# A graph layer with a mixer and experts on one core: normalised rows and their transposed form are kept in device memory between the sort and the gather

**Profiler page.** One profiled execution on the slowest core, in us unless ns is written; L12 is line 12 of the kernel. 1 busy time (PEld: TensorE's weight loads), 2 busy tenths in 40 slices (PEclk: granted clock), 3 DMA queues, 4 the chain that ended last, 5 costly groups with the idle time before them and its releaser, 6 DMA issues.

```text
span 3172.6 us, 38348 instructions
## 1 busy us (share of the span) xinstructions
PE 2452.0 (77%) x10265; PEld 1816.7 (57%) x10265; DVE 2038.8 (64%) x4693; ACT 1316.0 (41%) x2998; POOL 2184.4 (69%) x2105
## 2 busy tenths in 40 slices
PE   6787866677777788787787787886876865799997
PEld 2666655454444455564554554664654544688887
DVE  7989989455555656757657657657657546665522
ACT  3343331354444343343444344444443431455543
POOL 0566657777777777777777777777777774566653
PEclk9666665698998798898898898888988976799999
DMA  3111140554545345445444454453454347566552
GB/s 116 39 40 40 33 109 16 103 126 117 126 113 126 104 118 130 118 117 131 118 119 125 117 122 117 121 127 114 117 124 116 105 132 255 147 138 138 121 103 43
DMA packets 420776, 352.02 MB, mean 111 GB/s; under 512 B 252838, under 2 KB 362092, under 8 KB 420460
## 3 DMA queue, kind: packets, MB, share of 16 engines
q0 software_dynamic: 105664, 244.72, 29.5%
q1 hardware_dynamic: 306428, 97.05, 13.9%
q10 hardware_dynamic: 8496, 8.09, 0.7%
HBM read 284.10 MB, written 59.99 MB: 108 GB/s over the span
## 4 chain that ended last, share of the span: by engine, by line
POOL 25%; PE 24%; issue 11%; DVE 11%; DMA 9%; DVEq 1%; ACT 0%; POOLq 0%; SPq 0%; ACTq 0%
POOL rows L819 23%; PE ps L1025 6%; PE ps L1099 5%; DMA rows<-support,t_dst 5%; DVE R L1705 4%; DMA out<-y_w,zt 3%; PE ps L1215 3%; PE ps L1203 3%; POOL out L861 1%; PE ps L1059 1%; PE ps L1071 1%; PE ps L1042 1%; PE ps L1091 1%; PE ps L1072 1%; DVE xnT L1765 1%
## 5 line engine op out<-in xcount | busy, mean ns | idle before, releaser
L819 POOL DMA_INDIRECT rows<-support,t_dst x1624 | 1580.0, 973 | 494.9 <-issue 466.3
L1025 PE MATMUL ps<-rows,hot 128*128 128x256 f32 x3248 | 923.9, 434 | 387.6 <-DMA rows<-support,t_dst 237.5
L1705 DVE TENSOR_TENSOR R<-R,ps 128x256 f32 x1624 | 682.4, 420 | 695.2 <-PE ps L1025 490.9
L1025 PEld LDWEIGHTS ps<-rows,hot 128*128 128x128 f32 x3248 | 668.5, 216 | 626.5 <-DMA rows<-support,t_dst 327.8
L1365 ACT ACTIVATE hot<-is_low,t_w 128x128 f32<-128x128 bf16 x1624 | 691.0, 514 | 182.9 <-DVE is_low L1690 107.0
L793 POOL DMA_INDIRECT slots<-rec,st_pos x224 | 317.2, 1416 | 246.5 <-ACT rec L1278 94.5
L861 POOL DMA_INDIRECT out<-y_w,zt x105 | 166.3, 1584 | 167.4 <-DMA out<-y_w,zt 85.6
L966 PE MATMUL ps<-spread,piece 128*128 128x64 bf16 x1568 | 198.2, 302 | 106.4 <-DVE spread L1601 106.4
L966 PEld LDWEIGHTS ps<-spread,piece 128*128 128x128 bf16 x1568 | 189.9, 146 | 119.9 <-issue 74.3
L1215 PE MATMUL ps<-w_all,h_t 128*128 x840 | 196.4, 387 | 1.5 <-DVE y_w L2045 1.3
L1203 PE MATMUL ps<-zt_t,w_sel 128*128 128x256 f32 (+1 forms) x912 | 195.1, 368 | 1.8 <-issue 1.0
(11 more groups left out here) (298 smaller groups left out, 2960.7 us busy)
## 6 DMA issues: line engine op xcount, KB each, us to landing
rows<-support,t_dst POOLq DMA_INDIRECT x1624, 2.8
zt<-routed SPq DMA_DIRECT2D x48, 268.0 KB, 3.1
xa<-in_x SPq DMA_DIRECT2D x24, 512.0 KB
w_all<-in_L_ffn_W SPq DMA_DIRECT2D x16, 512.0 KB, 9.9
R<-zeros SPq DMA_DIRECT2D x1, 6400.0 KB, 29.3
xin<-in_x SPq DMA_DIRECT2D x12, 512.0 KB
support<-sup_sb ACTq DMA_DIRECT2D x12, 512.0 KB, 3.0
xf<-in_x SPq DMA_DIRECT2D x12, 512.0 KB
```

What stands on the lines that cost most here:

```text
L819: pool.indirect_dma_start(out=rows[h][:, j, :], out_offset=None, in_=support, in_offset=bass.IndirectOffsetOnAxis(ap=t_dst[a][:, col:col + ...
L1025: last = pe.matmul(ps[q][:, t * D:(t + 1) * D], lhsT=hot[o][:, q * 2 + t, :], rhs=rows[h][:, q * 2 + t, :], start=True, stop=True)
L1705: dve.tensor_tensor(out=there, in0=there, in1=ps[q][:, t * D:(t + 1) * D], op=ALU.add).then_inc(carried, 1)
```

**Timings so far.**

| | before |
|---|---|
| median of 3 runs | 3174.22 us |
| profiled execution, and its span | 3174.3 us, 3172.6 us |
| busy: PE, DVE, ACT, POOL | 2452.0, 2038.8, 1316.0, 2184.4 us |
| DMA issues of `xa<-in_x` | 24 of 512 KB |
| chain of waits, largest share | POOL rows L819, 23% |
| granted clock of TensorE, mean | 0.845 |

**Reference program.**

```python
xn = _layernorm(x)
# graph part: support = xn @ weight; agg = segment_sum(w[:, None] * support[src], dst)
#             relu(agg + bias + xn)
# mixer part: q, k, v = xn @ Wq + bq, ...; phi(t) = where(t > 0, t + 1, exp(t))
#             kv, k_sum over all rows (8 heads of 32); out = (q_phi kv) / (q_phi . k_sum + 1e-6)
#             h = LN(xn + out @ Wo + bo); LN(h + relu(h @ W1 + b1) @ W2 + b2), FF = 1024
x = x + gnn(xn, src, dst, edge_weight, weight, bias) + mix(xn)
x = x + moe(_layernorm(x))   # top 2 of 8 experts, 256 -> 512 -> 256, gelu
```

**Change tried.** In the sort, the sync engine stores each normalised group (`xnr`, rows) and its transposed form (`xnt`) to device memory. In the gather, the transposed form is loaded for keys (two buffers) and for queries (one), and the rows for the residual; `widen_keys`, `widen`, `turn_keys` and the copies out of PSUM that went with them are gone, and so is the store of `xnb` (rows plus the graph bias). `R` starts from the graph bias instead of zero, and the tail reads `xnr`. Of a group's pieces, the query is a step later but ahead of that step's edge products, the transposes of `h1` are ahead of them too, the hidden layer's 8 chunks lie in steps 8, 9 and 10 as 2, 3 and 3 instead of 4 and 4 in steps 9 and 10, and the last normalisation of a group is at step 20 instead of 17, its store at 21 instead of 18. Declarations of tiles and semaphores are left out below.

```diff
@@ -89,6 +89,7 @@
 KV_LAST = (NB - 1) * 5 // 6
 BEGIN = KV_LAST + 2
 EVERY = 12
+CHUNKS = {8: range(0, 2), 9: range(2, 5), 10: range(5, FC)}
 LOADED = BEGIN + FULL * EVERY + 12
 assert BEGIN + FULL * EVERY + 16 < STEPS_G
 
@@ -209,7 +210,8 @@
             W1, b1, W2, b2, ln1_g, ln1_b, ln2_g, ln2_b, gamma, beta, Wr, br, eW1, eb1, eW2, eb2, out):
     support = nc.dram_tensor("support", (NB * P, D), F32).ap()
     slots = nc.dram_tensor("slots", (NSLOT + STREAMS * DUMP, RECW), BF16).ap()
-    xnb = nc.dram_tensor("xnb", (NB * P, D), F32).ap()
+    xnr = nc.dram_tensor("xnr", (NB * P, D), F32).ap()
+    xnt = nc.dram_tensor("xnt", ((FULL + 1) * P, KC * GB * P), F32).ap()
     resid = nc.dram_tensor("resid", (NB * P, D), F32).ap()
     routed = nc.dram_tensor("routed", (E * CAP + PT, ZW), F32).ap()
 
@@ -324,12 +324,13 @@
         is_low = [alloc(early, f"is_low{h}", [P, P, HALF], BF16) for h in range(2)]
         iota_x = alloc(early, "iota_x", [P, P, HALF], BF16)
         nought = alloc(early, "nought", [P, 2 * (P + 4)])
-        apart = alloc(early, "apart", [P, 432 - E * HC])
-        xa = alloc(early, "xa", [P, GB, D])
+        apart = alloc(early, "apart", [P, 432 - E * HC + 160])
+        qT = alloc(early, "qT", [P, KC, GB * P])
         xf = alloc(early, "xf", [P, GB, D])
         xn = alloc(early, "xn", [P, GB, D])
-        xb2 = alloc(early, "xb2", [P, GB, D])
+        kT1 = alloc(early, "kT1", [P, KC, GB * P])
         xnT = alloc(early, "xnT", [P, KC, GB * P])
+        kT = (xnT, kT1)
         qneg = alloc(early, "qneg", [P, KC, GB * P])
         qphi = alloc(early, "qphi", [P, KC, GB * P])
         attnT = xnT
@@ -586,16 +583,30 @@
             with nc.allow_non_contiguous_dma(reason="bias columns, a few kilobytes"):
                 sp.dma_start(bq_col[:, :], bq.rearrange("(c p) -> p c", p=P)).then_inc(mixw_in, 16)
                 sp.dma_start(b1_col[:, :], b1.rearrange("(c p) -> p c", p=P)).then_inc(mixw_in, 16)
+            def keep_rows(g, nb):
+                sp.dma_start(xnr[ds(g * (GB * P), nb * P), :].rearrange("(t p) d -> p t d", p=P),
+                             xn1[:, 0:nb, :]).then_inc(xnr_stored, 16)
+
+            def keep_turned(g):
+                sp.wait_ge(trc_done, g + 1)
+                sp.dma_start(xnt[ds(g * P, P), :], xnT1[:, :, :].rearrange("p c n -> p (c n)")).then_inc(xnt_stored, 16)
+
             with sp.Fori(1, FULL) as g:
                 sp.wait_ge(xn_done, g)
                 load_x(xin, g, GB, x_in)
+                keep_rows(g - 1, GB)
+                keep_turned(g - 1)
             sp.wait_ge(xn_done, FULL)
             load_x(xin, FULL, 1, x_in)
+            keep_rows(FULL - 1, GB)
+            keep_turned(FULL - 1)
+            sp.wait_ge(xn_done, FULL + 1)
+            keep_rows(FULL, 1)
+            keep_turned(FULL)
             sp.wait_ge(op_done, KEPT)
             sp.wait_ge(oh_read, NQ + KEPT)
-            sp.wait_ge(z_ready, 1)
-            sp.dma_start(R[:, :, :].rearrange("p a d -> p (a d)").bitcast(BF16).rearrange("p (a w) -> p a w", w=ZEROS),
-                         zeros[:, None, :].to_broadcast([P, (NB + 1) * D * 2 // ZEROS, ZEROS])).then_inc(r_zero, 16)
+            sp.wait_ge(mixw_in, 16 * MIXW_DMAS)
+            sp.dma_start(R[:, :, :], row_b[:, 6:7, :].to_broadcast([P, NB + 1, D])).then_inc(r_zero, 16)
 
 
             for s in range(STREAMS):
@@ -612,9 +623,17 @@
 
             sp.dma_start(raws[0][:, 0:FIRST, :], table[:, 0:FIRST, :]).then_inc(first_in, 16)
             load_slots(0)
-            load_x(xa, 0, GB, xa_in)
+            sp.wait_ge(xnt_stored, STORES)
+            sp.wait_ge(xnr_stored, STORES)
+
+            def load_turned(to, g, done):
+                T = blocks(g) * P
+                sp.dma_start(to[:, :, 0:T], xnt[g * P:(g + 1) * P, :].rearrange("p (c n) -> p c n", c=KC)[:, :, 0:T]).then_inc(done, 16)
+
+            load_turned(kT[0], 0, kt_in[0])
+            load_turned(kT[1], 1, kt_in[1])
             load_slots(1)
-            load_x(xf, 0, GB, xf_in)
+            load_turned(qT, 0, qt_in)
             with nc.allow_non_contiguous_dma(reason="bias columns, a few kilobytes"):
                 for e in range(E):
                     sp.dma_start(b1_cols[:, e, :], eb1[e, :].rearrange("(f p) -> p f", p=P)).then_inc(cols_in, 16)
@@ -622,6 +641,9 @@
             def load_rows(to, a, g, done):
                 row = g * (GB * P)
                 sp.dma_start(to[:, 0:blocks(g), :], a[row:row + blocks(g) * P, :].rearrange("(t p) d -> p t d", p=P)).then_inc(done, 16)
+
+            load_rows(xn, xnr, 0, xn_in)
+            load_x(xf, 0, GB, xf_in)
 
             def load_expert(e):
                 for n, (w, chunks) in enumerate(((eW1, KC), (eW2, HC))):
@@ -630,11 +652,10 @@
 
             def first_tail_loads():
                 sp.wait_ge(ff2_done, FULL + 1)
-                sp.wait_ge(xnb_stored, STORES)
                 sp.wait_ge(resid_stored, 16 * FULL)
                 for g in range(3):
                     if g < 2:
-                        load_rows(xb[g], xnb, g, xb_in[g])
+                        load_rows(xb[g], xnr, g, xb_in[g])
                     load_rows(y[g], resid, g, y_in[g])
                 for k, a in enumerate((gamma, beta)):
                     sp.dma_start(lrow_b[:, k, :], a.partition_broadcast(P)).then_inc(late_in, 16)
@@ -652,23 +673,19 @@
             for s in range(STEPS_G + 2):
                 for b in kv_at(s):
                     g = b // GB + 1
-                    if b % GB == 0 and g <= FULL:
-                        sp.wait_ge(kxn_done, g)
-                        load_x(xa, g, blocks(g), xa_in)
-                    if b % GB == 0 and g == FULL + 1:
-                        sp.wait_ge(kxn_done, g)
-                        load_x(xa, 0, GB, xa_in)
+                    if b % GB == 0 and 2 <= g <= FULL:
+                        sp.wait_ge(kv_done, (g - 1) * GB)
+                        load_turned(kT[g % 2], g, kt_in[g % 2])
                 if s % WIN == 2 and s // WIN + 2 < NWIN:
                     load_slots(s // WIN + 2)
                 for g in range(FULL + 1):
-                    if local(g, s) == -1:
-                        row = g * (GB * P)
-                        sp.wait_ge(xnb_ready, g + 1)
-                        sp.dma_start(xnb[row:row + blocks(g) * P, :].rearrange("(t p) d -> p t d", p=P),
-                                     xb2[:, 0:blocks(g), :]).then_inc(xnb_stored, 16)
-                        if g < FULL:
-                            load_x(xa, g + 1, blocks(g + 1), xa_in)
-                    if local(g, s) == 18 and g < FULL:
+                    if local(g, s) == 2 and g < FULL:
+                        sp.wait_ge(q_done, g + 1)
+                        load_turned(qT, g + 1, qt_in)
+                    if local(g, s) == 7 and g < FULL:
+                        sp.wait_ge(var1_done, g + 1)
+                        load_rows(xn, xnr, g + 1, xn_in)
+                    if local(g, s) == 21 and g < FULL:
                         store_resid(g)
                         load_x(xf, g + 1, blocks(g + 1), xf_in)
                 if s == LOADED + 1:
@@ -687,7 +704,7 @@
 
             def load_xb(g):
                 if g <= FULL:
-                    load_rows(xb[g % 2], xnb, g, xb_in[g % 2])
+                    load_rows(xb[g % 2], xnr, g, xb_in[g % 2])
 
             def load_y(g):
                 if g <= FULL:
@@ -1026,20 +1043,14 @@
                                          start=True, stop=True)
                     last.then_inc(summed, 1)
 
-            def turn_keys(g):
-                pe.wait_ge(kxn_done, g + 1)
-                if g:
-                    pe.wait_ge(ktrc_done, g)
-                transposes(blocks(g), xn, (4, 5), ktr_done)
-
             def key_value(b):
                 g, j = b // GB, b % GB
-                pe.wait_ge(ktrc_done, g + 1)
+                pe.wait_ge(kt_in[g % 2], (g // 2 + 1) * 16)
                 if b:
                     pe.wait_ge(kraw_done, b)
                     pe.wait_ge(v_read, b)
                 for c in range(KC):
-                    last = pe.matmul(ps[6][:, :], lhsT=xnT[:, c, j * P:(j + 1) * P], rhs=wkv_sb[:, c, :],
+                    last = pe.matmul(ps[6][:, :], lhsT=kT[g % 2][:, c, j * P:(j + 1) * P], rhs=wkv_sb[:, c, :],
                                      start=(c == 0), stop=(c == KC - 1))
                 last.then_inc(kv_done, 1)
 
@@ -1053,10 +1064,12 @@
 
             def query(n, nb):
                 T = nb * P
-                pe.wait_ge(trc2_done, n + 1)
+                pe.wait_ge(qt_in, n * 16 + 16)
+                if n:
+                    pe.wait_ge(relu_done, n * FC)
                 for hh in range(KC):
                     for c in range(KC):
-                        last = pe.matmul(ps[4 + hh][:, 0:T], lhsT=wq_sb[:, c, hh * P:(hh + 1) * P], rhs=xnT[:, c, 0:T],
+                        last = pe.matmul(ps[4 + hh][:, 0:T], lhsT=wq_sb[:, c, hh * P:(hh + 1) * P], rhs=qT[:, c, 0:T],
```

(86 more changed lines are left out.)

**After the run.** About level: a run takes 0.22% more time than it did.

The changed kernel takes 3181.63 us (median of 14 runs, 3177.74 to 3184.93) against 3174.58 us of the kernel before (14 runs, 3169.98 to 3179.71). The ratio is 1.0022, with a 95% interval of 1.0014 to 1.0030: slower by about 7 us, where 24 us less was forecast. The profiled execution of the changed kernel has a span of 3183.3 us, 10.7 us more than before; at 3185.0 us it took longer than any of the 14 runs, so the profile shows somewhat more than the 7 us.

The account below looks back on a forecast made before the run. The prediction took GpSimd's gathers, one every 1.25 us, as the bound of the gather stage. It summed 3174 - 20 (waits) - 4 (long gathers) - 1 (copies) to about 3149 us and predicted 3150, range 3132 to 3171.

Parts of the forecast that it names:

- What set the pace: In the gather, GpSimd's indirect DMAs follow each other every 1.25 us, 0.95 busy and 0.30 of issue, whatever other engines do.
- Waits of 28.6 us that would nearly go: In the gather, GpSimd waits 28.6 us for something other than issue, 21.6 mid-gather for TensorE; 20 us would come back.
- Long gathers: In the gather, some 16 us of gathers lasting over 0.95 us, their cause seemingly untouched by the change; 4 us gained.
- the 45 us above the floor: 1624 gathers take 2075 us, against 2030 at 1.25 us each; only those 45 us can come back.
- Stores in the sort: 26 added stores of about 512 KB, each landing in 3.0 us, tiles needed only a pair of batches later; nothing counted.
- The rival of the forecast: In the sort, stores delay the scatters, 3.0 us for each of 26: 78 us against 25 gained, about 3227 us; slower 0.07.
- The 1 us for two small copies less: In the sort, two small copies less per group were to gain 1 us.
- 39 groups of loads against 24: Loads of the gather stay alike: 39 groups against 24 of x, with 13 stores less.
- The tail: After the gather, the tail was to keep its work, with no gain or loss counted.

**Why the prediction was wrong.**

**What set the pace: right.** The forecast took GpSimd's gathers, one every 1.25 us, as the bound of the middle stage. They are, and this is the main cause of the missing gain: with three quarters of the feed-forward contraction (588 TensorE matmuls) left out, the kernel before took 3176.95 us against 3174.14, and its gather stage 2074.4 us against 2073.7.

**Waits of 28.6 us that would nearly go, 20 us of gain: wrong, and the step that failed.** The forecast subtracted the idle time labelled "issue" (466.3 us) from all idle time ahead of the gathers (494.9 us) and took the rest for waiting. There were 93 pauses put down to TensorE, 28.3 us in all, 0.304 us each, and 1530 pauses with nothing waited for, 0.305 us each; the other 0.3 us is one pause put down to VectorE. Every gather has that pause. The changed kernel has 495.4 us of it. The gain of this term was 0, and all of the removed work was off the path.

**Long gathers, 16 us that the change doesn't touch, 4 us of gain: wrong in size and in cause.** The forecast took gathers that last longer than 0.95 us to be 16 of the 45 us above the floor, of a cause that the change leaves alone. The time above the median was 44.6 us before. Nearly all of it is VectorE's: an instruction that reads two tiles in SBUF, begun before the gather and still running 0.13 us after the gather's start, holds the gather up until it ends (206 of 208 cases). The change moves such instructions in time, and this is the main cause of the 7 us lost that the runs show. The removed work took 9.0 us of held-up gathers along. But the steps of the rest moved, and the additions of a bias to `h1` and to `xn` (`h<-h,row_b` and `xn<-xn,row_b`, 1.22 us each) now hold up gathers by 10.3 and 6.3 us in place of 3.9 and 0.8, the first of them because it starts 0.09 to 0.10 us ahead of a gather in 10 of 13 groups. In all it is 49.3 against 44.6 us. With `is_low` (the comparison that VectorE makes once in each of the 203 steps) and the long additions cut to a sliver in both kernels, before took 3141.04 and after 3138.40 us, their gather stages 2040.7 and 2040.3 us: the whole difference between them is gone. With the new steps put into the kernel before alone, the addition to `h1` held gathers up by 10.9 us, against 3.9 without them.

**Stores in the sort, nothing counted: right.** The first gather starts at 577.6 us, before at 577.8. The stores land in 4.6 and 5.4 us, not 3.0, and nobody waits for them. The rival of the forecast, 3227 us by stores on the scatters' path, didn't occur. The 1 us for two small copies less doesn't show either, as the 0.2 us is no more than noise. For the gather stage the forecast counted 39 groups of loads against 24; the 24 are the full groups alone, and like for like it is 39 against 26. Nothing in the result hangs on it.

**The tail, unchanged: right**, 522.1 us from the last gather on, before 521.1.

**What stays open.** The profiled stage grew by 9.9 us, of which held-up gathers are 4.7 us. 4.9 us are a median gather of 949 in place of 946 ns. It was 946 or 947 ns in four of the six other kernels that were run and 949 in two, neither by address nor by the stores: with a dummy tile that puts the changed kernel's ring buffers at their old addresses it was 946 ns and the time 3179.51 us; with the new steps alone in the kernel before, at old addresses too, it was 949 ns. One profile of each kernel can't tell whether it belongs to a kernel or to an execution. At old addresses, with a median of 946 ns as in the kernel before, the changed kernel's stage was 6.1 us longer than before and its held-up gathers 6.3 us more, at a ratio of 1.0013 (1.0003 to 1.0022); that is most of the measured 7 us. The lengths of held-up gathers are of one profile for each kernel; where VectorE's work in the gather was alike, two profiles gave 44.6 and 43.7 us, and two others 49.3 and 50.9, so the difference is larger than what two profiles of a kind differ by.

**What to carry to other kernels.**

Divide idle time by the number of pauses before calling it a wait: if a pause with a releaser is as long as one without, removing the releaser's work brings nothing. Where GpSimd's indirect DMAs set the pace, the cost of a VectorE instruction is not its busy time but whether it began just before a gather does, and how long it still has to go. What helps there is fewer or shorter instructions with both inputs in SBUF (with the longest cut to a sliver the kernel was 1.1% faster; with two of the long additions in four pieces each, the changed kernel's ratio to before went from 1.0022 to 0.9990), or a place for them just after a gather's start; moving pieces between steps for balance reshuffles these meetings blindly, and mending one can make the next: with the pieces, `is_low` held up gathers by 29.7 us in place of 19.2.

**What the runs showed of the hardware.**

An addition with one operand in PSUM holds up no gather (`R<-R,ps` over the gathers at 1236.79 and 1238.04 us, 0.94 and 0.95 us long), one of the same engine with both inputs in SBUF does, up to its end, by up to 1.03 us in the changed kernel. It has to be first: begun 0.02 us or more ahead of the gather, such instructions held it up in 206 of 208 cases, begun later, up to 0.13 us after its start, in 5 of 91. An addition that began 0.17 us after the start ran beside the gather with neither the longer for it, and one that began with a gather took 1.26 us in place of 1.22 and left the gather at 0.95. The gather thus keeps VectorE out only around its start, and not for its 0.95 us.

Less work on TensorE didn't make it less busy. It lost 196 transposes and was busy for 2478.8 us against 2452.0, at a mean granted clock of 0.821 against 0.845. Here is the middle of the gather stage, one window each (us, busy and count of PE, PEld, DVE, ACT, POOL, then the granted clock as a share of 2.4 GHz, DMA share, GB/s), before:

```profile
1100.00:1600.00 500.00, 390.82 (x1374) 279.59 (x1373) 327.30 (x721) 212.86 (x466) 380.59 (x393) 0.88 0.49 121
```

and after:

```profile
1100.00:1600.00 500.00, 398.67 (x1334) 277.03 (x1335) 312.98 (x692) 206.21 (x450) 381.08 (x391) 0.84 0.48 118
```

With less to do, TensorE was granted 0.84 in place of 0.88, and a matmul of the edge products took 453 ns in place of 434. Since GpSimd sets the pace, this didn't reach the time: GpSimd got through 391 gathers in this window where it had got through 393, a difference that the held-up and the slightly longer gathers make.
